# Perceiver block on one core: another order of ScalarE and VectorE work in the cross-attention, 64x32 tiles for the self-attention's values, constant products in two stages

**Profiler page.** The page is one execution under the profiler, slowest core; times in us unless marked ns, Lnnn a source line. Parts: engine busy times, 40 slices in busy tenths (PEclk is TensorE's granted clock), DMA queues, the critical chain, the costliest instruction groups (busy, mean ns, idle before and its releaser), DMA issues. The chain is left out here.

```text
span 1071.2 us, 32901 instructions
## 1 busy us (share of the span) xinstructions
PE 941.9 (88%) x12440; PEld 797.9 (74%) x12440; DVE 735.6 (69%) x2163; ACT 624.0 (58%) x1492; POOL 503.5 (47%) x614
## 2 busy tenths in 40 slices
PE   4899999999999987989997469999998429999998
PEld 3587888888888766877885257888877318889997
DVE  6277777777777766555655798677666666777874
ACT  2577777777777616335554776666654534445542
POOL 1354444444444402346665067777675033654443
PEclk9999999999999978999999689999999659999999
DMA  6111221131122227910003313333332368665501
GB/s 165 50 49 49 63 73 49 49 84 54 49 63 73 43 80 200 373 56 4 3 4 59 101 31 50 51 59 51 51 54 42 92 206 256 156 157 137 123 7 11
DMA packets 71959, 89.11 MB, mean 83 GB/s; under 512 B 24332, under 2 KB 51488, under 8 KB 71808
## 3 DMA queue, kind: packets, MB, share of 16 engines
q1 hardware_dynamic: 55776, 66.42, 20.2%
q0 software_dynamic: 16032, 20.62, 11.7%
HBM read 67.28 MB, written 21.99 MB: 83 GB/s over the span
## 5 line engine op out<-in xcount | busy, mean ns | idle before, releaser
L126 POOL TENSOR_TENSOR xa_cs<-xa_ctx,xa_cs 128x514 fp32r<-128x514 f32 x64 | 82.4, 1288 | 164.4 <-ACT xa_cs L649 161.3
L1900 POOL DMA_INDIRECT e_x<-rows,source x71 | 76.7, 1080 | 101.1 <-DVEq L1737 35.4
L655 ACT ACTIVATE xa_pr<-xa_pr,xa_nm 128x257 f32<-128x257 f32 x256 | 108.7, 498 | 3.2 <-DVE xa_nm L699 3.2
L703 DVE TENSOR_SCALAR xa_pT<-xa_ptp 128x512 f32<-128x512 f32 x128 | 88.5, 691 | 29.5 <-PE xa_ptp L518 21.1
L692 DVE TENSOR_SCALAR_CACHE_REDUCE xa_pr<-banks 128x257 f32<-128x257 f32 x256 | 93.7, 423 | 21.1 <-PE banks L508 20.6
L518 PE MATMUL xa_ptp<-xw_c_ident,xa_pr 128*128 128x128 f32 x512 | 81.9, 283 | 17.1 <-ACT xa_pr L655 15.8
L2579 ACT ACTIVATE e_h<-e_hb,rc_F_b 128x512 f32<-128x512 f32 x64 | 44.1, 689 | 88.5 <-PE e_hb L2525 88.5
L2525 PE MATMUL e_hb<-e_xTs,e_w1s 128*128 128x512 f32 x384 | 92.3, 401 | 1.9 <-issue 1.9
L2541 PE MATMUL e_yb<-e_w2s,e_hTs 128*128 128x256 f32 x768 | 89.5, 278 | 0.0
L1911 POOL DMA_INDIRECT out_x<-e_y,target x32 | 54.3, 1697 | 73.9 <-DVE e_y L2688 61.5
L2541 PEld LDWEIGHTS e_yb<-e_w2s,e_hTs 128*128 128x128 f32 x768 | 88.2, 188 | 0.1
(11 more groups left out here) (356 smaller groups left out, 2658.9 us busy)
## 6 DMA issues: line engine op xcount, KB each, us to landing
e_w<-in_F_W SPq DMA_DIRECT2D x16, 1024.0 KB, 9.4
w<-in_W SPq DMA_DIRECT2D x24, 512.0 KB, 10.2
xa_ctx<-in_ctxT SPq DMA_DIRECT2D x32, 257.0 KB, 2.8
xa_ctx<-in_ctxT SPq DMA_DIRECT2D x64, 128.5 KB, 3.1
rows<-xs_oT SPq DMA_DIRECT2D x4, 516.0 KB, 10.0
xs_oT<-in_x SPq DMA_DIRECT2D x4, 512.0 KB, 5.4
xa_vb<-vlx SPq DMA_DIRECT2D x64, 32.0 KB
base<-xs_oT SPq DMA_DIRECT2D x4, 512.0 KB, 2.6
```

Of the source, the lines that this page charges most:

```text
L126: pool.tensor_tensor(o["cs"][:, par, 1, :, 0:S], o["ctx"][:, slot, :, par, :], o["cs"][:, par, 0, :, 0:S], ALU.subtract).then_inc(o["cr_re ...
L655: act.activation(pr[:, par, g, :], pr[:, par, g, :], ACT.Exp, bias=nm[:, par, g:g + 1], scale=-1.0).then_inc(exp_ready, 1)
L703: dve.tensor_scalar(pT[:, par, 2 * h:2 * h + 2].rearrange("p g t c -> p (g t c)"), ptp[:], 1.0, None, ALU.min).then_inc(pT_ready, 1)
L1900: return pool.indirect_dma_start(out=out, out_offset=None, in_=rows, in_offset=bass.IndirectOffsetOnAxis(ap=index, axis=0))
```

**Old kernel.**

- median of 3 runs: 1074.19 us (1069.52 to 1077.84)
- the profiled execution: time, span: 1073.05 us, 1071.2 us
- TensorE busy: 941.9 us (88%)
- VectorE busy: 735.6 us (69%)
- ScalarE busy: 624.0 us (58%)
- GpSimd busy: 503.5 us (47%)
- granted TensorE clock, mean: 0.946 of full
- TensorE busy, 40 to 240 us (cross-attention): 189.04 of 200 us, clock 0.99
- TensorE busy, 400 to 415 us (end of merge, start of state space): 7.99 of 15 us
- granted clock, 400 to 410, 410 to 420, 420 to 425 us: 1.00, 0.50, 0.97
- TensorE busy, 500 to 540 us (self-attention): 40.00 of 40 us, clock 1.00

**Task.**

```python
# cross-attention, 16 heads of 16
q = heads(layernorm(x) @ Wq + bq); k = heads(ctx @ Wk + bk); v = heads(ctx @ Wv + bv)
attn = softmax(clip(q @ k.T * 0.25, -10000, 10000))
x = x + (attn @ v) @ Wo + bo
# state space, convolution of 4 taps within a sequence
xs, z = split(normed @ Win)
ssm_out = (silu(conv(xs) + cb) * sigmoid(z)) @ Wout_ssm
# self-attention within a sequence of 32 rows, 16 heads of 16
attn_out = (softmax(q @ k.T * 0.25) @ v) @ Wout * sigmoid(normed @ Wgate)
blended = ls1 * ((1 - alpha) * ssm_out + alpha * attn_out)
# then experts (top 2 of 8) on x + blended, three weighted steps, and a second block of experts
```

**Patch.** In a step of the cross-attention ScalarE takes the exponentials of block b before it stores the keys of b+2 and copies the context of b+3, not after. VectorE stores the second half of the transposed probabilities before it stores and transposes earlier outputs. In the self-attention the product of probabilities and values goes by 64x32 tiles, only the diagonal blocks of the values being multiplied, with the order of the rows of Wout2 changed to match; its result lies in two banks, and the values are projected into one bank where there were two. In the merge and state-space stages TensorE gets constant products (128x128 by 128x256) whose result nobody reads.

```diff
+def keep_busy(pe, out, fixed, moving, n):
+
+    for _ in range(n):
+        pe.matmul(out, fixed, moving, start=True, stop=True)
...
 # cross-attention, ScalarE
                 if not static(b) or b < B - 1:
                     store_k(b + 1, 1 - par, 1)
                     store_v(b + 1, 1 - par, (2 * slot + par + 1) % 4)
+                exponentials(b, par)
                 if not static(b) or b < B - 2:
                     store_k(b + 2, par, 0)
                 if not static(b) or b < B - 3:
                     high_context(b + 3, 1 - par, 1 - slot if par == 0 else slot)
-                exponentials(b, par)
...
 # cross-attention, VectorE
                 bounds(b, par)
                 if not static(b) or b >= 2:
                     normalise(b - 2, par)
+                if not static(b) or b >= 1:
+                    store_probabilities(b - 1, 1 - par, 1)
                 if not static(b) or b >= 3:
                     store_output(b - 3)
                 if not static(b) or b >= 2:
                     turn_output(b - 2)
-                if not static(b) or b >= 1:
-                    store_probabilities(b - 1, 1 - par, 1)
...
 # merge, TensorE
-            for i in range(NG):
+            for i, n in enumerate((3, 0, 5, 1)):
+                keep_busy(pe, banks[:, 3, 0:D], ident[:], rc["route"][:, 0:D], n)
                 turn(i)
+            keep_busy(pe, banks[:, 3, 0:D], ident[:], rc["route"][:, 0:D], 2)
...
 # state space, TensorE
+        warm = p.ps("ss_warm", [P, 512])
...
             steps(pe, step)
+            keep_busy(pe, warm[:, 0:D], wzx[:, 0, 0:P], wzx[:, 1, 0:D], 4)
             output(NS - 1, 1)
+            keep_busy(pe, warm[:, 0:D], wzx[:, 0, 0:P], wzx[:, 1, 0:D], 2)
...
 # self-attention
-    for name, n in (("Wqk2", 2 * D), ("Wv2", D), ("Wout2", D)):
+    for name, n in (("Wqk2", 2 * D), ("Wv2", D)):
         w.add(name, [P, 2, n], (whole, by_rows(io[name])))
+    w.add("Wout2", [P, 2, D], *[(quadrant(i), io["Wout2"].rearrange("(i k p) m -> i p k m", i=4, k=2)[i]) for i in range(4)])
...
-        vb = p.ps("sa_vb", [P, 2, 512])
+        vb = p.ps("sa_vb", [P, 512])
...
-        otb = p.ps("sa_otb", [P, 4, P])
+        otb = p.ps("sa_otb", [P, 2, 512])
...
                 if there(t, -1):
-                    if there(t, 1):
-                        pe.wait_ge(va_placed, t * 3)
-                        pe.wait_ge(vd_placed, t)
+                    if there(t, 0):
+                        pe.wait_ge(va_placed, t * 3 + 3)
+                        pe.wait_ge(vd_placed, t + 1)
...
-                    for k in range(2):
-                        for b in range(4):
-                            for r in range(2):
-                                mm = pe.matmul(otb[64 * r:64 * r + 64, k, L * b:L * b + L],
-                                               vbd[:, 1 - par, b, 2 * k + r, :], pT[:, 2 * r + k, L * b:L * b + L],
+                    for b in range(4):
+                        for g in range(G):
+                            for j in range(2):
+                                rows = slice(64 * j, 64 * j + 64)
+                                mm = pe.matmul(otb[L * g:L * g + L, j, L * b:L * b + L],
+                                               vbd[rows, 1 - par, b, g, L * j:L * j + L], pT[rows, 2 * (g % 2) + g // 2, L * b:L * b + L],
                                                start=True, stop=True, skip_group_check=True)
                     mm.then_inc(pv_ready, 1)
...
-                    dve.tensor_copy(oT[:], otb[:, 0:2, :]).then_inc(oT_stored, 1)
+                    dve.tensor_copy(oT[:], otb[:, :, 0:P]).then_inc(oT_stored, 1)
```

More of the change, by code:

```diff
@@ L1241, in self_attention_weights, with quadrant @@
     w.tensors.update(c_ident=rc["ident"], ls1=mw["ls1"])
-    for name, n in (("Wqk2", 2 * D), ("Wv2", D), ("Wout2", D)):
+    for name, n in (("Wqk2", 2 * D), ("Wv2", D)):
         w.add(name, [P, 2, n], (whole, by_rows(io[name])))
+    w.add("Wout2", [P, 2, D], *[(quadrant(i), io["Wout2"].rearrange("(i k p) m -> i p k m", i=4, k=2)[i]) for i in range(4)])
     return w
+def quadrant(i):
+    return lambda t: t[L * i:L * i + L]
 def self_attention_phase(nc, w, nT, sg, alpha, xb, stats, idle, ws, base, base_added, retired):
@@ L1290, in placed @@
             dst = vbd[rows, par, :, :, HD * j:HD * j + HD].rearrange("k b g d -> k (b g) d")
-            return dst, vb[rows, par, 0:D].rearrange("k (n d) -> k n d", d=HD)
+            return dst, vb[rows, 0:D].rearrange("k (n d) -> k n d", d=HD)
         @block.tensor
@@ L1330, in step @@
                             for j in range(4):
-                                mm = pe.matmul(vb[L * j:L * j + L, 1 - par, 64 * b:64 * b + 64], nT[:, k, P * (t + 1) + L * b:P * (t + 1) + L * b + L],
+                                mm = pe.matmul(vb[L * j:L * j + L, 64 * b:64 * b + 64], nT[:, k, P * (t + 1) + L * b:P * (t + 1) + L * b + L],
                                                wv[:, k, :].rearrange("p (g j d) -> p g j d", g=G, j=4)[:, :, j, :],
```

**Effect.** The kernel now needs 2.6% less time.

The changed kernel takes 1044.94 us (median of 4 runs, 1043.78 to 1046.19). The kernel before has a median of 1071.86 us with a fourth run added. The ratio of the two is 0.9744, 95% interval 0.9693 to 0.9795: faster by 2.0 to 3.1%, some 27 us by the medians, more than the forecast range allowed.

What follows compares the result with a forecast made beforehand. TensorE was taken to bound all three places. The terms 11 + 4 + 2 gave 17 us, from 1074 to 1057 us; the likeliest was put at 1059 us, as gains seldom add fully, with a range of 1048 to 1069 us.

Steps and rivals of the forecast that it cites:

- the size of the wait: Cross-attention: TensorE's transposes of the probabilities wait 15.8 us for ScalarE's exponentials; moving these ahead was counted as 11 us gained.
- The cut: Cross-attention: 11 of 15.8 us counted, since the context copy comes about 1.4 us later, leaving almost no slack.
- The way to the other side: Cross-attention: TensorE waits 0.3 us more per step on GpSimd, 19 us in 64 steps; 1096 us; slower had chance 0.04.
- VectorE's order: Cross-attention: VectorE's new order shortens no wait that ends last, so 0 us gained.
- The self-attention's tiles: Self-attention, product with the values: 64 smaller records save about 0.3 us in each of 16 tiles; 4 us counted.
- The constant products: State-space start: holding the clock returns 3.1 us, less up to 0.8 us of delay; 2 us counted.
- the feared 0.8 us: Before the first transposes: three constant products may push them back by up to 0.8 us.
- The products at the stage's end: End of the state-space stage: the constant products there only fill gaps, 0 us gained.

**Why the prediction was wrong.**

The prediction named the right cause and the right direction, 1059 us with a range of 1048 to 1069, and undersized the gain: 1044.94 us was measured, for 1071.86 before.

**The main cause.** ScalarE's exponentials moved ahead of the key store and the context copy in the cross-attention. With that alone the kernel took 1048.75 us for 1071.45, ratio 0.978 (0.973 to 0.983): 22.7 of the 27 us. TensorE no longer waits for the first two exponentials of a block; with only those two moved it took 1045.22 us for 1070.66, ratio 0.976.

**The step that failed: the size of the wait, counted as 11 us; it was worth 22.7.** It was taken from TensorE's idle time ahead of the transposes of the probabilities, 15.8 us waiting for ScalarE, and cut to 11 for a lack of slack. Both were wrong.
- TensorE's idle time is counted from the modelled end of the product in front, 0.28 us behind its start, where the next could have started after 0.12. The row of the weight loads, eight lines down the same page, had 28.7 us waiting for ScalarE, and its idle time fell by 22.3 (30.5 to 8.2) in the changed kernel. From the first to the last scores it became 20.2 us shorter with this part alone (330.9 to 310.7), 2.1 of it in the one long step at the start.
- The cut, because the context copy and GpSimd's subtraction would come 1.4 us later and have almost no slack, was not needed. The slack was read rightly: between GpSimd's end and the key projection that needs it lay 1.49 us before and 0.24 after (242.78 to 243.02 us). But a small slack is still no wait: over the whole stage the key projections' weight loads waited 1.0 us for GpSimd, 0.5 before. The worry has a ground, as the kernel with the exponentials between key store and copy shows (5.35 us a step for 5.20, ratio 1.007), but not in the order of the change. The way to the other side that the prediction named, 0.3 us more waiting for GpSimd in each step, didn't come.

**VectorE's order, counted as 0.** Right alone (1071.25 us for 1071.45, ratio 0.9988). With ScalarE's new order the traces differ by 2.2 us from the first to the last scores (310.7 without it, 308.5 with it): in every other step VectorE's small operations then hold up the second store of probabilities, and TensorE waits 0.21 us. One execution of each was profiled, so this is weakly shown.

**The self-attention's tiles, counted as 4 us.** The price of a tile was right: 5.80 us for 6.16, 0.3 having been forecast. The stage gained nothing all the same (109.2 us for 109.1), and the tiles alone took 1070.05 us for 1071.45, ratio 0.9991 (0.9965 to 1.0018). TensorE stopped for up to 1.3 us within runs of small products, eight times in the changed kernel's self-attention and 4.4 us in all; the kernels with the old tiles have no such stop. Each stop ended 1.2 to 1.5 us after the end of a 16 KB packet of the instruction queue. That the supply of instructions is the cause is argued from these times, not shown.

**The constant products, counted as 2 us.** Alone they took 1065.95 us for 1071.45, ratio 0.9955 (0.993 to 0.998), of which the trace accounts for 3.4 us. They held the clock: the first two product groups of the state-space stage took 1.97 and 1.89 us for 3.75 and 3.14. Of the feared 0.8 us ahead of the first transposes 0.4 came, and nothing was lost by it, as the next transposes waited for ScalarE. The products at the stage's end brought nothing, as forecast.

With 22.7 in place of 11 the forecast sum would have come out near the measured time, because the other two terms missed in opposite directions (4 counted and about 1 measured, 2 counted and 3 to 5 measured): that they cancel is luck. The four parts alone add up to 29.8 us by their medians, the whole brought 26.5 against the same 1071.45; the intervals hold the difference.

**What to carry to other kernels.**

Where TensorE waits, read the idle time at its weight loads beside that at its products: when products follow each other faster than their records last, the latter hides a part of a wait, here 0.16 us each time. When an operation is moved ahead in an engine's stream, write down the whole round of what it pushes back, from which operation it starts and how many steps it spans: of two places for the same four exponentials one gave 2.2% and the other cost 0.7%. An operation that is exactly as early as its reader needs is enough; only two of four had to move.

**What the hardware showed that was not expected.**

A small operation of VectorE was held until GpSimd's running one, a wide subtraction, ended. VectorE in the kernel with the exponentials between key store and copy, and GpSimd's operation beside it in the same timeline:

```profile
240.32 1.29 POOL L126 TENSOR_TENSOR xa_cs<-xa_ctx,xa_cs 128x514 fp32r<-128x514 f32 x1 [3.03 <-ACT xa_cs L649]
...
240.89 0.74 DVE L699 TENSOR_SCALAR xa_nm<-xa_mx 128x4 f32<-128x4 f32 x1
```

GpSimd ends at 241.61 us and VectorE's 128x4 operation at 241.63. All 61 of its kind that started during such a subtraction in this kernel ended 0.02 to 0.03 us after it. It takes 0.16 us where GpSimd is idle, and also where GpSimd runs its own 128x4 operation, as in 60 of the 64 steps before the change. The 64 took 11.8 us before, 19.2 with ScalarE's order alone and 47.3 here. The wide copy out of PSUM that VectorE ran at 240.29 us, beside the same GpSimd operation, took its usual 0.69 us. The Trainium skill's page "SBUF — State Buffer", section "SBUF: two separate sides", describes an exclusive lock of a port pair that the two share, held for a whole instruction; these ends, 0.02 us apart, agree. That the lock is the cause was not tested by a run.
